# A perceiver block: the context loop written out in a new order, and the key copy moved to ScalarE

### What is the reference?

```python
def _L0_xattn_ref(x, context, Wq, bq, Wk, bk, Wv, bv, Wp, bp):
    ...
    q = (x @ Wq + bq).reshape(b, l, H, D).transpose(0, 2, 1, 3)
    k = (context @ Wk + bk).reshape(b, s, H, D).transpose(0, 2, 1, 3)
    v = (context @ Wv + bv).reshape(b, s, H, D).transpose(0, 2, 1, 3)
    attn = jnp.einsum('bhld,bhsd->bhls', q, k) / jnp.sqrt(jnp.float32(D))
    attn = jax.nn.softmax(attn, axis=-1)
    out = jnp.einsum('bhls,bhsd->bhld', attn, v)
    ...
# of the later cross block, per context:
        A = jnp.einsum('bhsd,bhse->bhde', jax.nn.softmax(K / SCALE, axis=-1), V)
```

### What does the change do?

The loops of all engines are replaced by straight code, and the one order by one for each engine. `name+1` is the item for the next context, `+2` for the one after. Two M products follow one another, then another item. The items K are read from PSUM by ScalarE (ACT), which adds the bias, instead of by VectorE (DVE). The waits for banks are taken from the written-out order, and the waits that compared semaphores with values from the loop counter now compare with constants. What preceded the loop (T0, D0, S0, X0) is part of the orders.

```diff
-        ORDER = """
-            T1 K0 T2 K1
-            S1 K2 M0 M1 P0 M2 M3 T3 M4 M5
-            S2 Y0 M6 M7 K3 M8 M9 P1 M10 M11 V0 M12 M13
-            S3 M14 M15 V1 M16 M17 Z0 P2 M18 M19 V2
-            S4 M20 M21 V3 M22 M23 P3 M24 M25 V4 G0
-            S5 M26 M27 V5 P4 M28 M29 V6 M30 M31
-            S6 P5 D0 P6 E0 T0 S0 X0 F0
-            """.split()
-        AHEAD = {"T0": 2, "S0": 1}
+        PE_ORDER = """
+            V0+1 K1+1 K2+1 M2+1 M3+1 S1 M4+1 M5+1 P0 M6+1 M7+1 V1+1 M8+1 M9+1 S2 M10+1 M11+1 P1 V2+1 M12+1 M13+1
+            P2 M14+1 M15+1 S3 M16+1 M17+1 G0 V3+1 M18+1 M19+1 S4 M20+1 M21+1 P3 M22+1 M23+1 V4+1 V5+1 K3+1 V6+1
+            T0+2 M24+1 M25+1 S5 M26+1 M27+1 P4 M28+1 M29+1 T1+2 S6 M30+1 M31+1 P5 P6 D0+1 K0+2 T2+2 T3+2 S0+1
+            M0+2 M1+2 F0
+            """
+        ACT_ORDER = """
+            Y0 V0+1 K1+1 K2+1 S1 V1+1 S2 V2+1 S3 G0 V3+1 S4 V4+1 V5+1 K3+1 V6+1 T0+2 S5 T1+2 S6 E0 K0+2 T2+2
+            T3+2 S0+1
+            """
+        DVE_ORDER = """
+            F0+-1 M2+1 M3+1 M4+1 M5+1 M6+1 M7+1 Z0 M8+1 M9+1 M10+1 M11+1 M12+1 M13+1 M14+1 M15+1 M16+1 M17+1
+            M18+1 M19+1 M20+1 M21+1 M22+1 M23+1 M24+1 M25+1 M26+1 M27+1 M28+1 M29+1 M30+1 M31+1 D0+1 X0+1 M0+2
+            M1+2
+            """
+        POOL_ORDER = """
+            U0 B1+1 B2+1 R0 B3+1 Q0+2 Q1+2 B0+2 C0+1
+            """
+        OPENING = "TKVMQB"
+
+        def sequence(order):
+            for b in range(-2, NB - 1):
+                for token in order.split():
+                    name, _, ahead = token.partition("+")
+                    kind, i, m = name[0], int(name[1:]), b + int(ahead or 0)
+                    if m < (1 if kind in OPENING else 0) or m >= NB or (kind == "F" and m % 2 == 0):
+                        continue
+                    yield kind, i, m
+
...
+        BANKS = {it: PS[:, 5 + k % 3, :] for k, it in enumerate(spun)}
+        BEFORE = {it: old for old, it in zip(spun, spun[3:])}
...
+        def pe_context(pe):
+            for it in sequence(PE_ORDER):
+                if it in BEFORE:
+                    kind, i, m = BEFORE[it]
+                    pe.wait_ge(s[EVAC[kind]], evac_value(kind, i, m))
+                pe_item(pe, *it, BANKS.get(it))
...
+            elif kind == "K":
+                act.wait_ge(s["K_done"], 4 * m + i + 1)
+                c = k_cols(i)
+                act.activation(kT[mpar][:, c], J[:, 0:c.stop - c.start], ACT.Identity, bias=V["x0_bk"])\
+                    .then_inc(s["K_evac"], 1)
...
-            if kind == "K":
-                dve.wait_ge(s["K_done"], 4 * m + i + 1)
-                c = k_cols(i)
-                dve.tensor_scalar(kT[mpar][:, c], J[:, 0:c.stop - c.start], V["x0_bk"], None, ALU.add)\
-                    .then_inc(s["K_evac"], 1)
...
+        def pool_context(pool):
+            for kind, i, m in sequence(POOL_ORDER):
+                if kind == "Q" and i == 0:
+                    pool.wait_ge(s["max_ready"], m)
+                    pool_queries(pool, m, Qzb)
+                elif kind == "Q":
+                    pool.wait_ge(s["r_ready"], m)
+                    pool_queries(pool, m, Qz[m % 2])
+                elif kind == "B":
+                    pool_keys(pool, m, m % 2, i)
+                elif kind == "C":
+                    pool_centre(pool, m, m % 2)
+                elif kind == "U":
+                    pool_sum(pool, m, m % 2)
+                elif kind == "R":
+                    pool_scale(pool, m, m % 2)
...
-            with pe.Fori(0, n_loop - 1, 2) as bb:
-                pe_context(pe, bb, 0, True)
-                pe_context(pe, bb + 1, 1, True)
-            pe_context(pe, NB - 2, 0)
+            pe.wait_ge(s["consts"], 3)
+            pe_context(pe)
```

More of the change, by code:

```diff
@@ L279, in perceiver_kernel @@
         EVAC = {"T": "T_evac", "K": "K_evac", "V": "V_evac", "M": "m_reduced", "D": "r_ready", "G": "G_evac", "F": "F_evac"}
[L280 to L295, removed]
+        spun = [it for it in sequence(PE_ORDER) if it[0] in ROTATES]
+        BANKS = {it: PS[:, 5 + k % 3, :] for k, it in enumerate(spun)}
+        BEFORE = {it: old for old, it in zip(spun, spun[3:])}
         def rows_of(t):
@@ L306, in perceiver_kernel @@
         M_COLS = [slice(0, 401), slice(401, 801), slice(801, 1201), slice(1201, 1601)]
-        def bank(it):
-            return PS[:, BANKS[it], :]
         def evac_value(kind, i, m):
@@ L323, in pe_transposes, with pe_item @@
             mm.then_inc(s["T_done"], 1)
[L325 to L341, removed]
+        def pe_context(pe):
[4 more added lines that the diff above has]
+                pe_item(pe, *it, BANKS.get(it))
+        def pe_item(pe, kind, i, m, J):
+            mpar = m % 2
             if kind == "T":
@@ L373, in pe_item @@
                     pe.wait_ge(s["K_evac"], 4 * m + 4)
-                if looped or m > 0 or i > 0:
+                if m > 0 or i > 0:
                     pe.wait_ge(s["exp_done"], NU * m + i)
@@ L420, in pe_item, with act_context, act_item @@
                     mm.then_inc(s["F_done"], 1)
[L422 to L426, removed]
+        def act_context(act):
+            for it in sequence(ACT_ORDER):
+                act_item(act, *it, BANKS.get(it))
+        def act_item(act, kind, i, m, J):
+            mpar = m % 2
             if kind == "T":
@@ L457, in act_item, with dve_context, dve_item @@
                 act.activation(K2[mpar], K2[mpar], ACT.Exp, scale=0.5).then_inc(s["k2_exp"], 1)
[L459 to L463, removed]
-            k2 = K2[mpar].rearrange("p t (h d) -> p t h d", d=16)
-            if kind == "K":
-                dve.wait_ge(s["K_done"], 4 * m + i + 1)
-                c = k_cols(i)
-                dve.tensor_scalar(kT[mpar][:, c], J[:, 0:c.stop - c.start], V["x0_bk"], None, ALU.add)\
-                    .then_inc(s["K_evac"], 1)
-            elif kind == "M":
+        def dve_context(dve):
+            for it in sequence(DVE_ORDER):
+                dve_item(dve, *it, BANKS.get(it))
+        def dve_item(dve, kind, i, m, J):
+            mpar = m % 2
+            k2 = K2[mpar].rearrange("p t (h d) -> p t h d", d=16)
+            if kind == "M":
                 chunk, pair, g = i // 8, i // 4 % 2, i % 4
@@ L1516, in closing_pe @@
         def closing_pe(pe, first):
-            m, par = NB - 1, 1
-            pe_item(pe, "S", 1, m, par, None)
-            pe_item(pe, "P", 0, m, par, None)
+            m = NB - 1
+            pe_item(pe, "S", 1, m, None)
+            pe_item(pe, "P", 0, m, None)
             products_pe(pe)
@@ L1523, in closing_pe @@
             for i in range(2, 7):
-                pe_item(pe, "S", i, m, par, None)
+                pe_item(pe, "S", i, m, None)
                 if i == 5:
-                    pe_item(pe, "G", 0, m, par, PS[:, 7, :])
-                pe_item(pe, "P", i - 1, m, par, None)
+                    pe_item(pe, "G", 0, m, PS[:, 7, :])
+                pe_item(pe, "P", i - 1, m, None)
                 if i < 6:
@@ L1531, in closing_pe @@
                     next(first)
-            pe_item(pe, "P", 6, m, par, None)
-            pe_item(pe, "F", 0, m, par, PS[:, 4, :])
+            pe_item(pe, "P", 6, m, None)
+            pe_item(pe, "F", 0, m, PS[:, 4, :])
         def closing_act(act, first):
-            m, par = NB - 1, 1
+            m = NB - 1
             next(first)
             for i in range(1, 7):
-                act_item(act, "S", i, m, par, None)
+                act_item(act, "S", i, m, None)
                 if i == 1:
-                    act_item(act, "Y", 0, m, par, None)
+                    act_item(act, "Y", 0, m, None)
                 if i in (2, 3, 4):
@@ L1544, in closing_act @@
                 if i == 5:
-                    act_item(act, "G", 0, m, par, PS[:, 7, :])
-            act_item(act, "E", 0, m, par, None)
+                    act_item(act, "G", 0, m, PS[:, 7, :])
+            act_item(act, "E", 0, m, None)
             act.wait_ge(s["late_in"], 16)
@@ L1562, in closing_dve @@
             next(first)
-            dve_item(dve, "Z", 0, m, par, None)
+            dve_item(dve, "Z", 0, m, None)
             next(first)
@@ L1567, in closing_dve @@
             next(first)
-            dve_item(dve, "F", 0, m, par, PS[:, 4, :])
+            dve_item(dve, "F", 0, m, PS[:, 4, :])
         def closing_pool(pool, first):
             m, par = NB - 1, 1
-            pool_centre(pool, m, par)
             pool_sum(pool, m, par)
@@ L1581, in perceiver_kernel @@
         x_in = (s["early_in"], 16)
-        n_loop = NB - 2
         @block.sync
@@ L1590, in _ @@
             sp.dma_start(late[:, :], late_in).then_inc(s["late_in"], 16)
[L1591 to L1594, removed]
+            for n in range(2, NB):
+                sp.wait_ge(s["G_done"], n - 1)
+                load_ctx(sp, n, n % 2)
             for f in range(2):
@@ L1609, in _ @@
             next(norms[1])
-            pe_item(pe, "T", 0, 0, 0, PS[:, 4, :])
```

(38 more changed lines are left out.)

### Where does the old version spend its time?

How to read it: one execution, slowest core, us unless ns; L and a number is a source line. 1 busy time by engine, 2 the same in 40 slices (tenths; PEclk the granted TensorE clock), 3 DMA queues, 4 the chain that set the end, 5 groups by cost and what they waited for, 6 DMA issues and landing times.

```text
span 1057.5 us, 25774 instructions
## 1 busy us (share of the span) xinstructions
PE 917.9 (87%) x10743; PEld 605.6 (57%) x10743; DVE 578.0 (55%) x1101; ACT 438.1 (41%) x605; POOL 268.1 (25%) x305
## 2 busy tenths in 40 slices
PE   8899899899899899899899999697899669878854
PEld 5466566566566566566566566464644458645643
DVE  4756556455555555556556663526368543344386
ACT  3454555454455454555455554323210112232343
POOL 4243243243233243243243433103000000111000
PEclk9899999899999999999999999858689888777865
DMA  7000000010010010000000000000000000000000
GB/s 293 1 33 7 29 33 17 18 33 4 31 33 2 33 33 3 32 33 16 20 33 18 17 1 2 2 2 1 2 0 1 1 1 1 1 1 1 2 1 20
DMA packets 4382, 21.44 MB, mean 20 GB/s; under 512 B 672, under 2 KB 1712, under 8 KB 4144
## 3 DMA queue, kind: packets, MB, share of 16 engines
q1 hardware_dynamic: 4272, 19.72, 5.1%
HBM read 19.19 MB, written 0.52 MB: 19 GB/s over the span
## 4 chain that ended last, share of the span: by engine, by line
PE 72%; DVE 14%; issue 7%; ACT 6%; POOL 1%; DVEq 0%; ACTq 0%; POOLq 0%
PE PS L399 10%; PE PS L353 9%; PE PS L386 8%; PE PS L363 7%; PE PS L408 4%; PE PS L347 4%; PE PS L220 3%; DVE mx L474 3%; PE PS L381 3%; PE PS L669 2%; PE PS L322 2%; ACT arena L729 2%; PE PS L1008 2%; PE PS L859 2%; PE PS L658 2%
## 5 line engine op out<-in xcount | busy, mean ns | idle before, releaser
L474 DVE TENSOR_REDUCE mx<-PS 128x1 f32<-128x400 f32 (+1 forms) x480 | 249.4, 567 | 142.7 <-PE PS L363 142.7
L437 ACT ACTIVATE arena<-PS 128x2048 f32<-128x2048 f32 (+1 forms) x112 | 196.6, 1756 | 132.2 <-PE PS L386 132.2
L363 PE MATMUL PS<-kTb,Qzb 32*128 32x400 bf16 (+1 forms) x480 | 107.1, 336 | 14.5 <-DVE mx L474 8.1
L353 PE MATMUL PS<-early,arena 128*128 128x256 f32 (+1 forms) x416 | 118.8, 405 | 0.7
L386 PE MATMUL PS<-Qz,kT 32*128 32x256 f32 (+1 forms) x1664 | 115.7, 379 | 0.0
L399 PE MATMUL PS<-arena 128*32 128x192 f32 (+3 forms) x3328 | 114.4, 276 | 0.1
L399 PEld LDWEIGHTS PS<-arena 128*32 128x32 f32 (+1 forms) x3328 | 82.5, 110 | 38.9 <-issue 23.6
L263 POOL TENSOR_TENSOR rstd<-rstd,vecs 128x4 f32<-128x4 f32 x22 | 22.7, 1032 | 277.2 <-DVE rstd L250 277.2
L386 PEld LDWEIGHTS PS<-Qz,kT 32*128 32x128 f32 (+1 forms) x1664 | 87.6, 184 | 4.4
L353 PEld LDWEIGHTS PS<-early,arena 128*128 128x128 f32 (+1 forms) x416 | 68.1, 185 | 35.6 <-issue 20.5
L468 DVE TENSOR_SCALAR kT<-PS,vecs 128x512 f32<-128x512 f32 (+1 forms) x60 | 38.0, 632 | 78.7 <-PE PS L347 78.7
(11 more groups left out here) (294 smaller groups left out, 1338.2 us busy)
## 6 DMA issues: line engine op xcount, KB each, us to landing
arena<-ctx_in SPq DMA_DIRECT2D x16, 768.0 KB
late<-late_in SPq DMA_DIRECT2D x1, 4941.0 KB, 17.9
early<-early_in SPq DMA_DIRECT2D x1, 960.0 KB, 4.7
arena<-ctx_in SPq DMA_DIRECT2D x16, 32.5 KB
out<-arena SPq DMA_DIRECT2D x2, 256.0 KB, 2.0
vecs<-vecs_in SPq DMA_DIRECT2D x1, 35.5 KB, 4.5
```

Source lines behind the costliest of these rows:

```text
L353: mm = pe.matmul(J[0:r, (t % 2) * 256:(t % 2) * 256 + 256], ctxT[:, t * P:t * P + r], W["x0_WvK2"], start=True, stop=True)
L363: pe.matmul(J[:, 0:c.stop - c.start], Qzb[h, 2 * pair:2 * pair + 2, :], kTb[h, c], start=True, stop=True).then_inc(s["m_done"], 1)
L437: act.activation(PR[(mpar + i) % 2][0:r, :, 0:256 * len(ts)], PS[0:r, 0:4, 0:256 * len(ts)], ACT.Exp).then_inc(s["exp_done"], 1)
L474: dve.tensor_reduce(mx[:, g, pair, chunk:chunk + 1], J[:, 0:c.stop - c.start], AX_X, ALU.max)\
```

### What were the times without the change?

| | |
|---|---|
| median of 3 runs | 1051.94 us (1048.9 to 1060.26) |
| profiled execution | 1059.3 us, span 1057.5 us, mean granted clock 0.902 |
| TensorE matmul busy | 917.9 us (87%) |
| VectorE busy | 578.0 us (55%) |
| ScalarE busy | 438.1 us (41%) |
| GpSimd busy | 268.1 us (25%) |
| chain that ended last | PE 72%, DVE 14%, issue 7%, ACT 6%, POOL 1% |

### Faster or slower?

New time over old: 0.946, so faster.

The changed kernel takes 998.57 us in the median of four runs (994.4 to 1107.38), and the kernel before 1053.56 us beside it. The ratio is 0.946, with a 95% interval of 0.938 to 0.954: 55 us, or 5.4%, faster. The run of 1107.38 us had a mean granted clock of 0.708, against 0.900 to 0.902 in the other three, and is left out of the ratio.

What follows compares the result with a forecast made beforehand. TensorE was taken to bound the context stage. From 1052 us, 23 us for the loop's turns and 34 us for spreading the M products came off and 8 us for the new wait went on: 1003 us, 980 to 1027 in 8 of 10 cases.

Steps and rivals of the forecast that it cites:

- The turn of the loop: At each loop turn TensorE's chain holds 2.81 us of issue; writing the loop out saves seven times about 3.3 us, 23 us.
- The rival, that straight code would cost as much itself: Straight code costs as much issue time as the turns did; joined with ScalarE holding up TensorE, about 1055 us.
- a ScalarE that holds up TensorE for 4 us in every context: ScalarE, with copies, exponentials and Y0 in one order, delays TensorE 4 us or more a context; with costly straight code, about 1055 us.
- The crowding of the maxima: TensorE waits for banks VectorE has not reduced; spreading M products saves 2.3 us a context times 15, 34 us.
- The key copies: Moving the key copy to ScalarE adds some 2.5 us a context there, off the path, and frees VectorE.
- The wait for Y0: Y0 precedes ScalarE's copies of V0, K1, K2; without F, M2 lacks a bank about 2 us; 8 us with the opening's fill.

### Why was the prediction right in its sum, and where its steps missed?

The forecast was 1003 us and the kernel took 998.6. The direction and the sum were right. Of its terms, the turn of the loop was sized right. What the new orders take away was put at 34 us and came to some 59, and the new wait on the exponential Y0 was put at 8 us and came to some 21; as the two misses have opposite effects, the sum hides a part of both, and that is luck. The step that took the key copies to be off the path failed.

**The main cause.** TensorE bounds the context stage, and the change took away waits of TensorE, not work: it runs the same 10743 matmuls, and a pair of contexts, measured from G product to G product (the second block's, one a context), fell from 79.1 to 69.6 us. With the loop alone written out the kernel took 0.980 of the time before, a gain of 2.0 points, and the pair 75.7 us. The other 3.4 points, 75.7 to 69.6 us a pair, come from the new orders with the key copies on ScalarE. The spacing of the M products (which VectorE reduces to maxima) is their largest tested part: with four M products in a row at three places of each context of the new kernel, and nothing else changed, it took 0.981 of the time before instead of 0.946.

**The turn of the loop** (forecast: 23 us, seven turns of 3.3 us). Measured 21 to 22 us: 1039.1 against 1061.0 us, and 3.4 us a pair. The loop makes seven passes and so turns six times, not seven; the trace has six such gaps. At the one between 353.8 and 356.7 us TensorE had no instruction for 2.81 us, and then the granted clock was 0.50 for about 3.5 us. The page "Runtime: NRT & Kernel Launch" of the Trainium skill, section "Instruction fetch mechanics", says that a taken branch whose target is outside the two pages of instructions held must fetch it by DMA before execution goes on; by that rule a gap stands at each turn and none in straight code, and the traces agree: 2.81 us at the turn, and in the contexts of the straight code no wait for issue above 1.1 us. The rival, that straight code would cost as much itself, fell. The contexts that had no turn took 36.95 us in the loop and 36.84 us written out. (The forecast joined this rival to a ScalarE that holds up TensorE for 4 us in every context, and put the two at 1055 us. That figure still has the turns' 23 us taken off; without that its own terms make 1078 us.)

**The crowding of the maxima** (forecast: 2.3 us a context, 34 us, before the new wait is added). Contexts without an F product (the product that gathers the outputs, every second context) went from 36.84 us to 34.57 us, which is 2.27 us; those with one from 38.89 to 34.57 us, which is 4.32 us. That the first figure is so near the forecast is chance, for it already has the new wait in it. In a context without F TensorE waits 2.0 us for ScalarE's copy of V0 (the first values) and 0.24 us for that of K1 (keys), in one with F 0.24 us. With these added, both kinds were relieved of about 4.5 us, nearly twice the forecast; over the 13 contexts from the first G product to the fourteenth that is an estimate of 59 us taken away.

What they are made of is known in part. The weight loads of M waited 37.8 us for maxima between 100 and 520 us of the written-out old order, 3.4 us a context, and 4.7 us in the new kernel, 0.4 us a context. Four products in a row cost about 0.7 us a place, since three banks of PSUM are shared and a pair of reductions takes 1.06 us. But spreading them inside the old single order brought only 0.64 us a context (0.971 of the time before against 0.980), because TensorE then waited at other places, such as the copies of V. It takes the separate orders with it, in which the first maxima, K0 (the first keys) and the transposes of the next context are made before the old context ends. With the first two maxima put back behind the start of their context the new kernel took 0.960. Ahead of the K products TensorE waited 0.7 to 0.9 us in each context of the written-out old order, and not at all in the new kernel; the forecast did not have this, and no run tests it alone.

**The key copies** (forecast: off the path). This step failed: in the new kernel the chain of waits runs through the copy of K0 (0.70 us). In the old order the move alone made the kernel slower, 1.001 against 0.980, because the copy of K2 then stood behind a 1.88 us exponential in ScalarE's queue. In the new order giving the copies back cost about a point, 0.955 against 0.946, because the copy of K0 then stood ahead of the maximum from which the chain to Y0 starts. By the traces neither effect is mainly one of load: VectorE is busy 55% and ScalarE 47% of the time after. What counted was which queue holds the copy, and behind what.

**The wait for Y0** (forecast: 8 us in all, with the filling of the pipeline at the opening). The wait exists where it was forecast: TensorE has no bank for M2, the third M product of a context, until ScalarE, held by Y0 (the exponential of the second block's softmax), has copied V0. Its size in one context was right too, 2 us where no F product fills the gap. What was wrong is the total: eight of the sixteen contexts have no F product, and at 2 us each they make 16 us, not 8. TensorE waited 13.9 us for V0's copy in seven contexts, 2.0 us each, with 3.3 us more for K1's copy, and in three of the thirteen contexts the clock then fell, for 1.4 us each: about 21 us in all. The opening did not cost but gained: the first G product ended 5.4 us earlier than before, at 61.9 us. The part behind the last context load took 4.7 us longer, 483.1 against 478.4 us, for which no cause is shown. In the contexts with an F product the same chain sets the time, so F's 2.04 us, seen as 38.89 against 36.84 us in the written-out old order, only fill a wait that the others have. Crowding less the new wait was forecast as 26 us; by the profiles 59 less 21 us makes 38, and the written-out old order and the new kernel lie 37.6 us apart (1036.2 and 998.6 us).

The wait is not a gain left lying by. With Y0 behind the exponential of S1, G0 (the G product) later to suit it, and GpSimd copying the second quarter of the keys before it sums what Y0 gives, the kernel took 0.942 of the time before, within the intervals of the new kernel's 0.946: the next context was loaded later and TensorE waited for that and for other copies instead. Whether Y0 can be moved without moving G0 was not tried.

### What carries over to other kernels?

Where one engine is busy nine tenths of a stage, look for short waits between its instructions too: where products overlap in the profile such waits hide in the busy time, which here fell by 51 us with no matmul less. When PSUM banks rotate, put a group of other work at least as long as the reader's time for the banks between uses, and give each engine an order of its own, so that a copy never stands behind a long instruction that has nothing to do with it. Before moving one item, follow every engine's queue from it: one exponential put four items later cost a tenth of the kernel through a key copy on a third engine.

### What did the runs show of the hardware that was not expected?

- A stall of TensorE can be paid twice. In the new kernel no matmul ran from about 149.8 to 151.8 us; the granted clock was 1.00 in the gap, 0.50 from 154 to 157 us, and 1.00 again from 158 us; that context took 35.95 us and not 34.57. The two levels are 2.4 and 1.2 GHz. The page "TensorE: Matmul & The Clock Gate" of the Trainium skill, section "What's actually happening", says that the clock gate has these two settings only, and by that rule what lies between, like the 0.90 from 153 to 154 us, is a mean over a stretch with both. The trace agrees: at 154 to 157 us the reading is 0.50 in each microsecond.
- The same gap did not always cost it. In the new kernel seven contexts have the gap of 2.0 us and three of them were longer. With the first two maxima put back behind the start of their context nearly every second one was longer, and with the M products crowded again every second one, at 39.4 to 40.9 us. In the kernel before, the clock fell at four of the six turns of the loop; those contexts took 42.1 to 43.8 us and the other two 41.3 and 40.9 us. What decides it is not shown here.
- Waits on register values cost at most 0.1 us a context beside waits on constants: 36.95 against 36.84 us.
